# Head 0's first pass and turn made tile by tile in the projections' block; stacks copied from the on-chip parts; values copied by ScalarE

### Which function is being tuned?

```python
Q = (x @ Wq.T + bq).reshape(b, s, H, hd)
K = (x @ Wk.T + bk).reshape(b, s, H, hd)
V = (x @ Wv.T + bv).reshape(b, s, H, hd)
...
scores = (gt * scores_cross + (1.0 - gt) * scores_conv) * scale   # both are products of Q, mixed by W_cross and shifts, with K
causal = jnp.tril(jnp.ones((s, s), dtype=bool))
scores = jnp.where(causal[None, None], scores, -jnp.inf)
attn = jax.nn.softmax(scores, axis=-1)
out = jnp.einsum('bhqk,bkhd->bqhd', attn, V).reshape(b, s, H * hd)
return out @ Wo.T + bo
```

### Which lines change?

`attn0_project` now also makes all 43 first-pass products of head 0, their maxima and the turn. GpSimd issues the copies of head 0's stacks straight from `parts`, six for a tile's keys and six for its queries, where the block of scores loaded them from DRAM; the stores to DRAM for the other heads stay. The order of the items of a tile changes, the projections' ring of bank pairs goes from 4 to 3, and the two banks left are the first pass's. ScalarE copies the values out of the banks. `attn0_scores` starts with head 0's second pass and head 1's first.

```diff
+FIRST_BANK, FIRST_RING = 6, 2
+def p1_width(q, j, half):
+    return P * max(0, min(4 * j + 3, (q - half) // 2) - 4 * j + 1)
+def p1_diag(q, j, half):
+    return q % 2 == half and q // 8 == j
+def p1_halves(q, j):
+    return sorted((half for half in range(2) if p1_width(q, j, half)), key=lambda half: p1_diag(q, j, half))
+def p1_products(core, QS, KS, ps, q, j, half):
+    nc, w, diag = core.nc, p1_width(q, j, half), p1_diag(q, j, half)
+    tile = lambda k: slice(HALF * half, HALF * half + k)
+    if diag:
+        for part in range(2):
+            nc.tensor.matmul(ps[:, w - P:w], core.lower2[tile(HALF), part], core.above2[tile(HALF), part],
+                             start=(part == 0), stop=True, skip_group_check=True)
+    return nc.tensor.matmul(ps[:, 0:w], QS[tile(STK), q * P:(q + 1) * P], KS[tile(STK), j * T0:j * T0 + w],
+                            start=not diag, stop=True, skip_group_check=diag)
...
+    def first_keys(self, queue, parts, half, u, of_parity):
+        at, cols = HALF * half, slice(u * T0 // 2, (u + 1) * T0 // 2)
+        src, dst, done = parts[0:HD0, 1, :, 0, of_parity(half)].bitcast(F32), self.KS[0], self.first_k[u]
+        pairs = dst[at:at + 2 * HD0, cols].bitcast(F32)
+        for part in range(N_PARTS):
+            queue.dma_start(pairs[part::N_PARTS], src[:, part]).then_inc(done, 16)
+        queue.dma_start(dst[at + 2 * HD0:at + 3 * HD0, cols].bitcast(F32), src[:, HI]).then_inc(done, 16)
+    def first_queries(self, queue, parts, half, u):
+        at, cols = HALF * half, ALL.at(u)
+        src, dst, done = parts[0:HD0, 0, :, 0].bitcast(F32), self.QS[0], self.first_q[u]
+        pairs = dst[at:at + 2 * HD0, cols].bitcast(F32)
+        for part in range(N_PARTS):
+            queue.dma_start(pairs[part::N_PARTS], src[:, HI]).then_inc(done, 16)
+        queue.dma_start(dst[at + 2 * HD0:at + 3 * HD0, cols].bitcast(F32), src[:, LO]).then_inc(done, 16)
...
+    first_keys_read = 16 * 6
...
+    ITEMS_OF = [(KI, VI, MI, QI), (KI, QI, VI), (KI, QI, VI), (QI, KI, VI)]
+    ITEMS = [(u, x) for u in range(ALL.n) for x in ITEMS_OF[u]]
     AT = {item: n for n, item in enumerate(ITEMS)}
-    RINGS = 4
+    RINGS = 3
+    FIRST_OF = [[(q, j, half) for q in range(max(TB * u, QBLK0), TB * (u + 1)) for j in range(q // 8 + 1) for half in p1_halves(q, j)]
+                for u in range(ALL.n)]
+    unit_of = lambda n_tile, a, b: FIRST_OF[n_tile][len(FIRST_OF[n_tile]) * a // 4:len(FIRST_OF[n_tile]) * b // 4]
+    BEHIND = {(1, QI): unit_of(0, 0, 2), (1, VI): unit_of(0, 2, 4), (2, QI): unit_of(1, 0, 2), (2, VI): unit_of(1, 2, 4),
+              (3, QI): unit_of(2, 0, 1), (3, KI): unit_of(2, 1, 3), (3, VI): unit_of(2, 3, 4)}
...
+    LAST = [key for key in FIRST_OF[3] if key[1] == 0] + [key for key in FIRST_OF[3] if key[1] == 1]
+    UNITS = [key for item in ITEMS for key in BEHIND.get(item, [])] + LAST
+    UNIT_AT = {key: n for n, key in enumerate(UNITS)}
+    TURN = len(UNITS)
...
+                sp.wait_ge(m_sb, 1)
+                for half in range(2):
+                    dst = stacks.QS[0][HALF * half + STK:HALF * half + AUG, :].bitcast(F32)
+                    sp.dma_start(dst.rearrange("r (e c) -> r e c", c=P), mrow[:].bitcast(F32)).then_inc(m_in, 16)
...
+                pool.wait_ge(filled, 4)
+                for u, x in ITEMS:
+                    if x == KI:
+                        pool.wait_ge(bank_read, by_vector(AT[u, KI]))
+                        for half in range(2):
+                            stacks.first_keys(pool, parts[u % 2], half, u, of_parity)
+                    if x == QI:
+                        pool.wait_ge(bank_read, by_vector(AT[u, QI]))
+                        for half in range(2):
+                            stacks.first_queries(pool, parts[u % 2], half, u)
+                pool.wait_ge(neg_s, 1)
+                nc.gpsimd.tensor_copy(coarse[:], neg[:]).then_inc(coarse_s, 1)
+                pool.wait_ge(coarse_s, 1)
+                nc.gpsimd.tensor_copy(mparts[:, HI], coarse[:]).then_inc(part_s, 1)
+                nc.gpsimd.tensor_tensor(mparts[:, LO], neg[:], coarse[:], ALU.subtract).then_inc(part_s, 1)
+                for u in range(ALL.n):
+                    pool.wait_ge(stacks.first_k[u], first_keys_read)
+                    pool.wait_ge(stacks.first_q[u], first_keys_read)
...
+                        if u >= 2:
+                            act.wait_ge(stacks.first_k[u - 2], first_keys_read)
+                            act.wait_ge(stacks.first_q[u - 2], first_keys_read)
...
+                    elif x == VI:
+                        act.wait_ge(filled, 1)
+                        act.wait_ge(bank_full, n + 1)
+                        for j in range(2):
+                            dst = VV[:, u * TB + 2 * j:u * TB + 2 * j + 2, :, 0:HD0]
+                            op = nc.scalar.copy(dst, bank((u, x), j).rearrange("p (k h f) -> p k h f", k=2, h=NH0))
+                        op.then_inc(v_read, 1)
...
+                def maximum(key):
+                    slot, (q, j, half) = UNIT_AT[key], key
+                    dve.wait_ge(p1_ps, slot + 1)
+                    nc.vector.tensor_reduce(mx[:, q, 2 * j + half:2 * j + half + 1], first_bank(slot)[:, 0:p1_width(q, j, half)],
+                                            AX_X, ALU.max).then_inc(p1_read, 1)
...
-                    elif x == VI:
-                        dve.wait_ge(bank_full, n + 1)
-                        for j in range(2):
-                            dst = VV[:, u * TB + 2 * j:u * TB + 2 * j + 2, :, 0:HD0]
-                            op = nc.vector.tensor_copy(dst, bank((u, x), j).rearrange("p (k h f) -> p k h f", k=2, h=NH0))
-                        op.then_inc(bank_read, 1)
...
+                    for key in BEHIND.get((u, x), []):
+                        maximum(key)
+                for key in LAST:
+                    maximum(key)
+                dve.wait_ge(p1_read, len(UNITS))
+                nc.vector.tensor_reduce(neg[:], mx[:], AX_X, ALU.max, negate=True).then_inc(neg_s, 1)
...
+                dve.wait_ge(p1_ps, TURN + 1)
+                nc.vector.tensor_copy(mrow[:], first_bank(TURN)[0:N_PARTS * NBLK, 0:P]).then_inc(m_sb, 1)
...
+                def first_unit(key):
+                    slot, (q, j, half) = UNIT_AT[key], key
+                    if slot == 0:
+                        pe.wait_ge(stacks.rows_in[0], 16 * 6)
+                    pe.wait_ge(stacks.first_q[q // TB], first_keys_read)
+                    for u in range(min(q // TB, 2 * j + 1) + 1):
+                        pe.wait_ge(stacks.first_k[u], first_keys_read)
+                    wait(pe, p1_read, slot - FIRST_RING + 1)
+                    p1_products(core, stacks.QS[0], stacks.KS[0], first_bank(slot), q, j, half).then_inc(p1_ps, 1)
+                def turn():
+                    pe.wait_ge(p1_read, TURN - FIRST_RING + 1)
+                    pe.wait_ge(part_s, 2)
+                    nc.tensor.transpose(first_bank(TURN)[:, 0:P], mparts[:].rearrange("p a q -> p (a q)"), core.ident[:]).then_inc(p1_ps, 1)
...
                     mm.then_inc(bank_full, 1)
+                    for key in BEHIND.get((u, x), []):
+                        first_unit(key)
                 pe.wait_ge(wm_in, 16 * 3)
-                pe.wait_ge(bank_read, MOD_AFTER + 1)
+                freed(pe, MOD_AFTER)
                 pe.wait_ge(out.w_in, 16 * 3)
                 out.bias(PS[:, MOD, 2 * MOD_COLS:2 * MOD_COLS + DC])
                 modulate(core, wm_in_sbuf, PS[:, MOD], range(MOD0, 2 * MOD_COLS)).then_inc(mod_ps, 1)
+                for key in LAST:
+                    first_unit(key)
+                turn()
...
-        first = [(h, q, j, half) for h in range(NH0) for q in range(QBLK0, NBLK) for j in range(q // 8 + 1) for half in halves(q, j)]
+        first = [(h, q, j, half) for h in range(1, NH0) for q in range(QBLK0, NBLK) for j in range(q // 8 + 1) for half in halves(q, j)]
...
-        read, written, freed, summed, left, placed, turns = [], [], [], {}, {}, {}, []
+        read, written, freed, summed, left, placed, turns = [], [], [], {}, {}, {0: 0.0}, []
...
             def opening(queue, half):
 
-                for u in range(LAID, ALL.n):
-                    stacks.load(queue, 0, half, stacks.first_in[u], u * T0, (u + 1) * T0)
...
-                maxima(0)
...
-                    if m == 0 and qc == 0 and half == 0:
-                        pe.wait_ge(m_in[h % 2], N_MAX * (h // 2 + 1))
+                    if h and m == 0 and qc == 0 and half == 0:
+                        pe.wait_ge(m_in[h % 2], N_MAX * (uses(h) + 1))
```

More of the change, by code:

```diff
@@ L613, in __init__ @@
         self.rows_in = [core.sem(f"a0s_rows_in{p}") for p in range(RING)]
-        self.first_in = [core.sem(f"a0s_first_in{u}") for u in range(ALL.n)]
+        self.first_q = [core.sem(f"a0s_first_q{u}") for u in range(ALL.n)]
+        self.first_k = [core.sem(f"a0s_first_k{u}") for u in range(ALL.n)]
     def more(self, st):
@@ L675, in attn0_project @@
```

(96 more changed lines are left out.)

6 lines of the change are left out of this document (3 added, 3 removed).

### What does the profiler show before the change?

How to read it: one execution, slowest core, us unless ns; L and a number is a source line. 1 busy time by engine, 2 the same in 40 slices (tenths; PEclk the granted TensorE clock), 3 DMA queues, 4 the chain that set the end, 5 groups by cost and what they waited for, 6 DMA issues and landing times. The chain is left out here.

```text
span 1640.2 us, 31753 instructions; the slowest of 8 cores (1629.6 to 1640.2 us)
## 1 busy us (share of the span) xinstructions
PE 1460.8 (89%) x13200; PEld 1043.4 (64%) x13200; DVE 952.6 (58%) x1891; ACT 647.0 (39%) x1235; POOL 123.9 (8%) x254
## 2 busy tenths in 40 slices
PE   6699999999999967999999999887796799788978
PEld 2585444444444436999988999655784455585547
DVE  5458878887888349744367434474223455455545
ACT  2413666666666623111111111267232355324541
POOL 2100103110111000000000000000000000400022
PEclk9876999999999789999999999998998799899999
DMA  6274332323230201212112221020696300010000
GB/s 184 102 199 65 50 50 48 53 50 51 47 53 8 50 19 44 85 52 64 39 39 78 59 57 39 22 60 1 162 234 174 108 1 1 1 54 1 1 1 17
DMA packets 75553, 99.42 MB, mean 61 GB/s; under 512 B 15094, under 2 KB 58710, under 8 KB 73745
## 3 DMA queue, kind: packets, MB, share of 16 engines
q1 hardware_dynamic: 68108, 92.99, 22.1%
q10 hardware_dynamic: 4774, 3.00, 0.8%
q0 software_dynamic: 2560, 1.92, 0.7%
HBM read 83.77 MB, written 11.36 MB: 58 GB/s over the span
## 5 line engine op out<-in xcount | busy, mean ns | idle before, releaser
L1229 DVE TENSOR_REDUCE a0s_mx<-PS 128x1 f32<-128x512 f32 (+3 forms) x688 | 350.0, 563 | 74.7 <-PE PS L1317 67.0
L1287 ACT ACTIVATE a0s_PT<-PS 128x1024 f32<-128x1024 f32 (+1 forms) x208 | 201.4, 993 | 111.2 <-PE PS L1340 107.1
L1317 PE MATMUL PS<-a0s_KS,a0s_QS 49*128 49x512 f32 (+3 forms) x688 | 219.7, 436 | 2.2 <-PEq L714 2.2
L1361 PE MATMUL PS<-a0s_PT,a0s_VU 128*17 128x384 f32 (+3 forms) x1624 | 169.9, 431 | 0.0
L1340 PE MATMUL PS<-a0s_QS,a0s_KS 51*128 51x512 f32 (+3 forms) x640 | 166.7, 427 | 1.6 <-ACT a0s_PT L1287 1.4
L1317 PEld LDWEIGHTS PS<-a0s_KS,a0s_QS 49*128 49x128 f32 x688 | 116.9, 202 | 72.4 <-DVE a0s_mx L1229 56.3
L1520 PE MATMUL PS<-f_B,f_w_hi 128*128 128x420 f32 x384 | 137.7, 359 | 17.6 <-DVE f_tmp L1609 9.9
L1561 ACT ACTIVATE f_tmp<-PS,f_sh 128x420 f32<-128x420 f32 x64 | 39.2, 612 | 256.0 <-PE PS L1522 245.8
L1522 PE MATMUL PS<-f_B,f_w_lo 128*128 128x420 f32 x384 | 136.3, 355 | 0.0
L1521 PE MATMUL PS<-f_B,f_w_hi 128*128 128x420 f32 x384 | 135.9, 354 | 0.0
L1522 PE MATMUL PS<-f_A,f_w_lo 128*128 128x420 f32 x320 | 113.0, 353 | 0.0
(11 more groups left out here) (263 smaller groups left out, 2512.0 us busy)
## 6 DMA issues: line engine op xcount, KB each, us to landing
strip<-kpad SPq DMA_DIRECT2D x32, 600.0 KB, 5.8
f_raw<-in_h SPq DMA_DIRECT2D x32, 512.0 KB, 3.7
a0s_QS<-q_parts SPq DMA_DIRECT2D x29, 256.0 KB, 5.0
k_parts<-a0p_parts SPq DMA_DIRECT2D x16, 256.0 KB, 3.3
q_parts<-a0p_parts SPq DMA_DIRECT2D x8, 512.0 KB, 4.8
f_raw<-in_w SPq DMA_DIRECT2D x16, 256.0 KB, 2.7
a0s_KS<-k_parts SPq DMA_DIRECT2D x29, 128.0 KB, 5.4
a0s_QS<-q_parts SPq DMA_DIRECT2D x29, 128.0 KB, 5.9
```

What stands on the lines that cost most here:

```text
L1229: nc.vector.tensor_reduce(mx[h % 2][:, q, 2 * j + half:2 * j + half + 1], ps[:, 0:width(q, j, half)], AX_X, ALU.max).then_inc(p1_read, 1)
L1287: nc.scalar.activation(pt[:, :, lo:(qc + 1) * T0], PS[:, at:at + 2, lo - qc * T0:T0], ACT.Exp).then_inc(exp_done, 1)
L1317: nc.tensor.matmul(ps[:, 0:w], QS[h % RING][tile(half, STK), q * P:(q + 1) * P], KS[h % RING][tile(half, STK), j * T0:j * T0 + w], start=n ...
L1361: mm = nc.tensor.matmul(PS[32 * g:32 * g + n_out, bank, i0 * P:part.stop * P], v, probs[:, g, i0:part.stop], start=(kt == 0), stop=(kt >= ...
```

### What were the times without the change?

| | before |
|---|---|
| time, median of 3 (lowest, highest) | 1641.46 us (1639.20, 1642.62) |
| the profiled execution: time; span of its slowest core | 1641.98 us; 1640.2 us |
| spans of the 8 cores | 1629.6 to 1640.2 us |
| busy share of the span: TensorE, VectorE, ScalarE, GpSimd | 89%, 58%, 39%, 8% |
| first-pass products and their reductions (16 heads) | 688 each, 43 per head |
| reductions: busy in all, mean of one | 350.0 us, 563 ns |

### Faster or slower?

The edit cost 3.2% of the run time.

| | before | after |
|---|---|---|
| median (lowest, highest), 4 runs each | 1642.04 us (1639.20, 1642.83) | 1688.37 us (1688.01, 1710.04) |
| ratio to before, 95% interval | | 1.0318 (1.0235 to 1.0400) |
| profiled execution: time; span of its slowest core | 1641.98 us; 1640.2 us | 1688.01 us; 1686.2 us |
| TensorE, VectorE, ScalarE, GpSimd busy | 89%, 58%, 39%, 8% | 87%, 56%, 39%, 9% |

The change made the kernel 46 us slower. (The run of 1710.04 us, in which one core was at a granted clock of 0.904 in place of 0.930, is in the ratio and widens its interval; the medians' own ratio is 1.028.) All of it has arisen by the time head 1's first pass ends: its negated maximum comes at 162.9 us before and 208.7 after, and from there to that of the last head it is 384.5 us before and 383.7 after. Only the first 210 us need reading.

A forecast was written before the change was run, and what follows sets the result against it. One serial stretch replaces another: 31 us removed, but the first exponential comes at 150.5 us, 8.5 later than 142.1, through saturated TensorE, tail and opening. With some 4 us of head 1's products: 12.5 us slower, 1654 us, range 1641 to 1667.

The forecast's parts named there:

- projections end later: Projections: 27 of head 0's 43 products lengthen saturated TensorE's queue, which stands at most groups of units; 17 us.
- modulation's one-column products: Modulation behind the projections: starts near 114.5 us and still takes 11.68 us, until 126.
- first pass behind the modulation, 16 products in place of 43: Tail behind the modulation: the last 16 units take 8.8 us, until 135.
- negated maximum of head 0 to first exponential: Tail and scores block's opening: 6.4 us to 141.4, block change 2.2 us to 143.5, opening 7.2 us to 150.5.
- head 1's early products still to do: After the first exponential: some 4 us of a TensorE that is 98% busy in the heads.
- low parts ahead of the maxima at three groups: Projections: VectorE must first finish keys' or queries' low parts, so TensorE waits some 2.7 us at three groups.
- the turn and the change of blocks: Between first pass and scores block: 6.4 us with the turn and its copy, then 2.2 us for changing blocks.
- ten DMA issues and the table load: Scores block's opening: ScalarE issues 10 of 18 copies before its table load, 1.3 us; together 7.2 us.
- The strongest way to the other side: Projections: units fit TensorE's and VectorE's gaps, 8 us not 17; time near 1637 us; faster by over 0.2% had 0.14.

### Why the direction was right and the size wrong

Main cause: 27 of head 0's 43 first-pass products were put into TensorE's queue among the projections' items, where TensorE had no time to spare and now waits as well: from the projections' first product to the modulation's it took 38.6 to 41.5 us before, over the eight cores, and 77.7 to 82.8 after. With all 43 taken out of there and put behind the modulation, nothing else changed, it was 40.6 to 41.7 us again and 22.2 of the 46.3 us of the whole kernel came back. Giving the 43 a third bank there brought 9.9 more. The last 14.1 us went when first pass and turn returned to the scores' block, and with only the on-chip copies, the order of items, the shorter ring and ScalarE's values kept, the kernel took 1.0004 (0.9981 to 1.0027) of the time before.

I forecast +12.5 us, 1654 with a range to 1667, and it took +46. The chain of terms was the right one, but four of its five terms were too small, and the fifth was right by luck. By the traces of the slowest cores:

| step | forecast | measured |
|---|---|---|
| projections end later | +17 us | +37.0 (96.2 to 133.2) |
| modulation's one-column products | 0 | +3.5 |
| first pass behind the modulation, 16 products in place of 43 | 8.8 us | 13.7 us |
| negated maximum of head 0 to first exponential | 15.5 us | 16.5 us (before: 7.6) |
| head 1's early products still to do | +4 | +8.5 |

**The step that failed: 17 us for the projections.** It was made of 8.1 us for three waits of 2.7 us and 8.9 us for the products themselves (27 at 0.55 us, less an overlap of 6 us). The 37.0 us that were measured are made of 8.1 for a wait that I had not seen, 6.9 for a lower clock, 11.4 for maxima and 10.6 for the products. The mechanism that I had named, low parts ahead of the maxima at three groups, was right: the three waits are 2.78, 3.14 and 3.31 us, and putting the products behind the values alone cut the waits for maxima from 11.4 to 3.9 us and the time by 9.1. Two terms stood at nothing, and they make 15.0 of the 20.0 us that were missed. The first is a wait of 8.1 us for the constant rows of head 0's stack: the changed kernel still issues them behind the first store of queries, which had been harmless while the first to need them stood in the scores' block. Small copies aren't quick: the last was issued at 78.9 and TensorE went on at 82.8. Issued at the queue's head they left a wait of 4.4 us, and the time fell by 4.6, hardly more than the scatter. The second is the clock: behind these waits it was at 1.2 GHz for part of the items, and the values of three tiles took 15.3 us in place of 8.4. The rest is that the maxima's waits were 3.3 us more than forecast and the products' own time 1.7 us.

The granted clock is 1.00 from 60 to 74 us, and 0.83 and 0.84 in the two stretches with and behind the wait of 8.1 us. The Trainium skill, "TensorE: Matmul & The Clock Gate", section "HAM oscillation — how this bites in real kernels", describes a kernel whose waits for DMA return TensorE to half rate, so that each next group starts cold. By that section the traces agree for this wait.

**The modulation at 11.68 us** was taken as a constant. Its time follows the granted clock of its own stretch. Over the cores of all the kernels that were run, 63 readings, it takes 11.3 to 11.8 us at 0.67 to 0.71, 13.4 to 14.4 us at 0.54 to 0.58 and 15.1 to 15.5 us at 0.50 to 0.52. Behind projections without first-pass products it fell into one of the first two groups, behind those with them into one of the last two. The +3.5 us compares one core of each; before the change half of the cores took 13.8 to 14.3 us, and by medians over the cores it is +2.4.

**8.8 us for the last 16 products** took the pace of three banks (23.7 us for 43; the reductions of these same 16 took 9.1 us before). The change has two. With two, TensorE and VectorE alternate: 33.1 us for all 43, and 24.0 with a third bank, both at a granted clock of 0.50. I had counted with two banks only for the waits in the projections.

**The serial end**, 15.5 us from head 0's negated maximum to the first exponential, was right within 1 us by luck, as two errors cancelled. For the turn and the change of blocks I had 8.5 us, and it took 5.4. From the new block's first issue to the exponential I had 7.0 us, ten DMA issues and the table load, and it took 11.1: the table was loaded 7.7 us into the block, but TensorE's queue begins there with a product of head 1 that waited 13.6 us for its constant rows, with head 0's scores behind it. An order with head 0's scores first moved the first exponential 3.2 us ahead, right behind the table load. It won nothing, as head 1's negated maximum came no sooner (44.7 to 45.3 us behind head 0's, where it had been 43.6 to 45.8), and the heads behind it took longer on every core.

**4 us for head 1's early products** was 8.5: head 1's negated maximum came 20.8 us behind the first exponential before and 29.3 us after. Those are the slowest cores; over all it is 19.8 to 20.8 before and 27.0 to 29.3 after.

The strongest way to the other side, that the products fit into gaps, had no gap to go into: the trace showed TensorE at 20.00 of 20 us there.

What can't be divided cleanly: the 6.9 us for the slower values are read from the trace and not isolated. With the constant rows issued early the wait was shorter on every core, but on four of the eight the granted clock of the projections was as low as 0.77 and they took as long as in the change (77.8 to 78.2 us). So the waits and the low clock don't go one for one, and which wait lowers the clock for how long stays open. Of the 14.1 us of the serial end, the shares of turn, change of blocks, loads and table were not run one by one.

### What carries over to other kernels?

Work moved ahead out of a serial stretch pays only where the engine that does it has idle time; here TensorE was full, and the new work brought waits with it, which the queue's order passes on to everything behind. For each moved product ask what it waits for (every operand, the constant ones too), through how many buffers it goes, and which other work the reading engine has to do first. And a serial stretch may be hiding other things: this one covered the next head's loads, the table load and a share of the next head's work, and all of that came into the open once it was gone.

### What did the runs show of the hardware?

Going from two to three banks in a loop of TensorE and VectorE took it from 33.1 to 24.0 us for 43 products at 1.2 GHz (a granted clock of 0.50 both times), the largest effect of a single number here.

A series of 72 products with one column each took 11.3 to 11.8 us at a granted clock of 0.67 to 0.71, 13.4 to 14.4 us at 0.54 to 0.58 and 15.1 to 15.5 us at 0.50 to 0.52, and cores of one and the same execution fell into different groups.

GpSimd's small copies between on-chip buffers took 3.3 us (16 KB) and 3.8 us (32 KB) from issue to landing (medians of 24 each). The Trainium skill, "DMA: Bandwidth & Descriptors", section "Anatomy of one DMA — SWDGE (gpsimd) path", has a fit of 2.0 us plus bytes by 436e3 per us; its figures make 2.1 us an estimate for 32 KB. The measurement is 1.7 us longer, and it decides here.
